# Layer norms centred by one matmul, attention queries in four 64x64 tiles, casts moved to GpSimd

## The edit

The norm's first matmul now has the matrix `centre`, the identity minus the matrix of means, so that its result in PSUM is already x minus its mean. The square and the last product read that bank, and the subtraction goes. Norm weights are multiplied into the weight matrices on the chip, once, and biases are carried through them by one-column matmuls, so that the extra VectorE step of norms 1 and 2 goes. A pair of heads' queries is computed by four matmuls on 64x64 tiles into two banks; ScalarE copies a pair out in four copies of 64 partitions by 512. The casts to bf16 of images 0 to 2 are on GpSimd, those of image 3 stay on VectorE. The places of all stages were set anew. The Gelu table's load is written ahead of the wait for its input.

```diff
-FIRST = {"mean_c": P, "vectors": len(VECTORS), "wq": P, ..., "wk_apart": P}
+FIRST = {"mean_c": P, "centre": P, "vectors": len(VECTORS), "wq": P, ..., "wk_apart": P, "wv_apart": P}
...
-    for h in range(H1):
+    for h in range(0, H1, 2):
         out.append(("queries", b, h))
         if h:
-            out.append(("round_query", b, h - 1))
+            out += [("round_query", b, h - 2), ("round_query", b, h - 1)]
...
-        def z_banks(b):
-            return 4 if b == B - 1 else 2
+        def z_sets(b):
+            return 2 if b == B - 1 else 1
+
+        def z_bank(b, h, half):
+            return R[:, h // 2 % z_sets(b) * 2 + half, :]
...
+            # GpSimd
+            def round_query(b, h):
+                if b == B - 1:
+                    return
+                pool.wait_ge(g["z_copied"], (b * H1 + h) // 2 + 1)
+                if b and h == 0:
+                    pool.wait_ge(g["fin_mm"], b)
+                nc.gpsimd.tensor_copy(z16[:, :, h, :]..., z[:, :, h, :]...).then_inc(g["z_cast"], 1)
...
             # TensorE, norms
-                mm(ln_bank(b, which, i, 0), t["mean_c"], ln_in(b, which, i), ...).then_inc(g["ln_mean"], 1)
+                mm(ln_bank(b, which, i, 0), t["centre"], ln_in(b, which, i), ...).then_inc(g["ln_ctr"], 1)
...
             # TensorE, queries
-                if h >= z_banks(b):
-                    pe.wait_ge(g["z_copied"], b * H1 + h - z_banks(b) + 1)
-                mm(R[:, h % z_banks(b), :], abd[:, h, :], xn, start=True, stop=True).then_inc(g["z_mm"], 1)
+                if h // 2 >= z_sets(b):
+                    pe.wait_ge(g["z_copied"], (b * H1 + h) // 2 - z_sets(b) + 1)
+                for odd in range(2):
+                    for half in range(2):
+                        last = mm(z_bank(b, h, half)[half_rows(odd ^ half), :], abd[half_rows(half), h + odd, half_rows(half)],
+                                  xn[half_rows(half), :], start=True, stop=True)
+                last.then_inc(g["z_mm"], 1)
 
             def tokens(b, r):
 
-                pe.wait_ge(g["z_copied"], b * H1 + H1 - z_banks(b) + 1 + r)
                 if r == 0:
+                    pe.wait_ge(g["z_copied"], (b + 1) * H1 // 2)
...
+            # TensorE, fold
+            def fold_(i):
+                if i == 0:
+                    ...    # five one-column matmuls: wq, wk, wq_apart, wk_apart, wv_apart times ln1_b
+                ...        # later: wfc1 times ln2_b, wproj times the bias of v
...
             # ScalarE
-                A(ln_bufs(b, which, i)["ln_q"], ln_bufs(b, which, i)["ln_d"], ACT.Square).then_inc(g["ln_sq"], 1)
+                A(ln_bufs(b, which, i)["ln_q"], ln_bank(b, which, i, 0), ACT.Square).then_inc(g["ln_sq"], 1)
...
             def fc1(b):
+                nc.scalar.preload_act_table(ACT.Gelu)
                 act.wait_ge(g["fc1_mm"], b + 1)
...
             def queries(b, h):
-                act.wait_ge(g["z_mm"], b * H1 + h + 1)
-                A(z[:, :, h, :], R[:, h % z_banks(b), :].rearrange("p (i q) -> p i q", q=W), ACT.Copy).then_inc(g["z_copied"], 1)
+                act.wait_ge(g["z_mm"], (b * H1 + h) // 2 + 1)
+                for odd in range(2):
+                    for half in range(2):
+                        last = A(z[half_rows(half), :, h + odd, :],
+                                 z_bank(b, h, half)[half_rows(odd ^ half), :].rearrange("p (i q) -> p i q", q=W), ACT.Copy)
+                last.then_inc(g["z_copied"], 1)
...
             # VectorE
-            def ln_mean(b, which, i):
-                ...
-                TT(ln_bufs(b, which, i)["ln_d"], ln_in(b, which, i), ln_bank(b, which, i, 0), ALU.subtract).then_inc(g["ln_ctr"], 1)
+            def fold_(i):
+                dve.wait_ge(g["fold_mm"], i + 1)
+                if i == 0:
+                    nc.vector.tensor_copy(fold[:, 0:5], O[:, 0:5]).then_inc(g["fold_in"], 1)
+                    weights = pack["first"][:, pack["first"].shape[1] - 6 * P:]
+                    TS(weights, weights, v["ln1_w"], None, ALU.mult).then_inc(g["folded"], 1)
+                    return
...
-                TT(ln_dst(b, which, i), buf["ln_d"], buf["ln_r"], ALU.mult).then_inc(g["ln_norm"], 1)
-                if which < 3:
-                    dve.wait_ge(g["ln_norm"], ln_no(b, which, i) + 1)
-                    TS(x_ln[:], ln_dst(b, which), v[f"ln{which}_w"], v[f"ln{which}_b"], ALU.mult, ALU.add).then_inc(g["ln_out"], 1)
+                TT(ln_dst(b, which, i), ln_bank(b, which, i, 0), buf["ln_r"], ALU.mult).then_inc(g["ln_norm"], 1)
```

More of the change, by code:

```diff
@@ L74 @@
 VECTORS = ["ln1_w", "ln1_b", "proj_b", "ln2_w", "ln2_b", "fc1_b", "fc2_b", "attn_b", "gamma", "beta"]
-FIRST = {"mean_c": P, "vectors": len(VECTORS), "wq": P, "wk": P, "wv": P, "wq_apart": P, "wk_apart": P}
+FIRST = {"mean_c": P, "centre": P, "vectors": len(VECTORS), "wq": P, "wk": P, "wv": P, "wq_apart": P, "wk_apart": P, "wv_apart": P}
 REST = {"ident": P, "mean_all": P, "shift_half": P, "den_select": P, "window_mask": UPB * 2 * GK + P,
@@ L117, in window_stages @@
     out = [("keys", b), ("round", b)]
-    for h in range(H1):
+    for h in range(0, H1, 2):
         out.append(("queries", b, h))
         if h:
-            out.append(("round_query", b, h - 1))
-    out += [("tokens", b, 0), ("round_query", b, H1 - 1)] + [("tokens", b, r) for r in range(1, TOKS)]
+            out += [("round_query", b, h - 2), ("round_query", b, h - 1)]
+    out += [("tokens", b, 0), ("round_query", b, H1 - 2), ("round_query", b, H1 - 1)] + [("tokens", b, r) for r in range(1, TOKS)]
     for r in range(STAGES):
@@ L133, in window_stages @@
     return out + unify[-1]
-HEAD = [*layernorm_stages(0, 1), ("project", 0), ("split", 0), ("apart", 0), ("project_v", 0), ("first_max", 0), ("products",),
+HEAD = [("fold", 0), *layernorm_stages(0, 1), ("project", 0), ("split", 0), ("apart", 0), ("project_v", 0), ("first_max", 0), ("products",),
         *(("first_max", i) for i in range(1, QT * 2)), *((n, 0, 0) for n in ("max_neg", "max_rows", "max_parts"))]
@@ L144, in lanes @@
     maxima = [x for b in range(B) for half in range(2) if b or half for x in max_stages(b, half)]
-    rest = [*project_stages(1), *project_stages(2)]
+    rest = [("fold", 1), *project_stages(1), *project_stages(2)]
     for b in range(B - 1):
@@ L156 @@
     "values": [
-        6, 10, 14, 21, 23, 26, 32, 35, 38, 44, 48, 54, 54, 59, 62, 66, 72, 77, 79, 82, 85, 91, 93, 99, 104, 106, 108, 114, 119, 124, 127,
-        131, 136, 139, 144, 146, 150, 155, 157, 164, 171, 175, 175, 182, 185, 188, 192, 195, 201, 202, 207, 211, 216, 219, 222, 227, 230,
-        236, 239, 244, 246, 253, 256, 257,
+        8, 10, 14, 20, 27, 28, 31, 33, 38, 44, 45, 52, 53, 58, 65, 65, 73, 76, 76, 82, 89, 92, 95, 98, 103, 107, 112, 114, 120, 123, 129,
+        130, 134, 140, 147, 147, 153, 153, 159, 166, 168, 170, 173, 179, 185, 188, 188, 194, 197, 204, 208, 213, 213, 220, 224, 229, 232,
+        235, 240, 243, 246, 250, 254, 258,
     ],
     "rest": [
[11 rows of a table removed]
[11 rows of a table added]
     ],
     "last": [
-        263, 267, 269, 270, 272, 273, 274, 276, 276, 277, 277, 277, 278, 278, 278,
+        258, 259, 266, 266, 271, 275, 277, 281, 281, 282, 282, 282, 282, 282, 282,
     ],
     "maxima": [
[9 rows of a table removed]
[9 rows of a table added]
     ],
@@ L232, in build @@
         t["unit_select"] = t["unit_select"][0:M1_ROWS + UQ, :].rearrange("p (u m) -> p u m", u=UPG)
+        fold = sb("fold", [P, 7])
+        q_bias, k_bias, qa_bias, ka_bias, va_bias, fc1_bias, proj_bias = (fold[:, i:i + 1] for i in range(7))
         eps = sb("eps", [P, 1])
@@ L285, in build @@
         last_ln = {n: idle[i // 2][:, i % 2 * HALF + (i // 2) * 2 * HALF:][:, 0:HALF]
-                   for i, n in enumerate(("ln_d", "ln_q", "ln_l", "ln_r"))}
+                   for i, n in enumerate(("ln_q", "ln_l", "ln_r"))}
         xh = sb("xh", [P, HALF])
@@ L324, in build @@
         names = """x0_in first_in x_in rest_in early_in fills pool_fills unit_sel_done abd_mm gbd_mm abd_done
-            ln_mean ln_ctr ln_sq ln_var ln_log ln_rstd ln_norm ln_out
+            ln_ctr ln_sq ln_var ln_log ln_rstd ln_norm
             qk_mm v_mm qk_hi qk_rst qk_mid qk_lo qk_dram qk_in v_copied
-            apart_mm apart_in fmax_mm fmax_red max_mm max_red negmax negmax_t mx_h mx_r mx_m mx_done shift_in
+            fold_mm fold_in folded apart_mm apart_in fmax_mm fmax_red max_mm max_red negmax negmax_t mx_h mx_r mx_m mx_done shift_in
             st_mm exp_done pv_mm o_copied den_mm den_log rden_done den_prod rden_new o_normed proj_mm x1_done
@@ L343, in build @@
         lns = [a for name, *a in timeline if name == "ln_mean"]
-        affine = [a for a in lns if a[1] in (1, 2)]
         def ln_no(b, which, i=0):
@@ L368, in ln_bank @@
             elif which == 4 and i + 1 < unify_parts(b):
-                bank = R[:, 3, :]
+                bank = R[:, 2 + k, :]
             elif which == 4 and b == B - 1:
@@ L383, in ln_dst @@
```

(87 more changed lines are left out.)

## The computation

```python
def reference(x, ...):                       # x: 4 images, 64 channels, 32 x 32
    # layer 0: norm over channels, 4-head attention over 1024 tokens, projection, norm, MLP
    x_ln = layernorm(x over c, ln1_w, ln1_b)             # (x - mu) * rsqrt(var + 1e-5) * w + b
    q, k, v = split(einsum('bhwc,oc->bohw', x_ln, qkv_w))            # 4 heads of 16
    attn = softmax(q k^T / sqrt(16)); x = x + proj_w @ (attn v) + proj_b
    x_ln2 = layernorm(x over c, ln2_w, ln2_b)
    x = x + fc2_w @ gelu(fc1_w @ x_ln2 + fc1_b) + fc2_b
    # layer 1: norm without weights, windowed attention (8 heads of 64, 32 keys back), then a
    # second norm, a batch norm of x @ W.T and a recurrence over the 1024 tokens
    t = t + attn1(norm(t));  t = t + ffn1(norm(t))
    return t
```

## Baseline

| quantity | before |
|---|---|
| time, median of three | 521.78 us |
| time of the profiled execution | 517.36 us |
| span in its trace | 515.4 us |
| TensorE (PE) busy | 446.7 us (87%) |
| VectorE (DVE) busy | 323.5 us (63%) |
| ScalarE (ACT) busy | 285.3 us (55%) |
| GpSimd (POOL) busy | 14.5 us (3%) |
| chain that ended last, by engine | PE 63%, DVE 14%, ACT 12%, DMA 6%, issue 2% |
| mean granted TensorE clock | 0.961 of full speed |

### Its profile

How to read it: one execution, slowest core, us unless ns; L and a number is a source line. 1 busy time by engine, 2 the same in 40 slices (tenths; PEclk the granted TensorE clock), 3 DMA queues, 4 the chain that set the end, 5 groups by cost and what they waited for, 6 DMA issues and landing times.

```text
span 515.4 us, 7862 instructions
## 1 busy us (share of the span) xinstructions
PE 446.7 (87%) x3244; PEld 174.2 (34%) x3244; DVE 323.5 (63%) x576; ACT 285.3 (55%) x475; POOL 14.5 (3%) x18
## 2 busy tenths in 40 slices
PE   7887989999999788987999999998987668985884
PEld 2422223232234332222344432222433113542583
DVE  2596979899898358786897456742432634523414
ACT  2402856667773563666774775788456364081342
POOL 8200000000000000000000000000000000000000
PEclk9955999999999999999999999999999999998997
DMA  7470270008100000045000000000000000000003
GB/s 294 113 122 1 51 135 2 0 2 159 27 0 3 1 2 2 0 95 91 0 1 4 1 0 2 2 1 1 1 3 0 1 0 0 3 1 2 0 1 83
DMA packets 7476, 15.54 MB, mean 30 GB/s; under 512 B 1424, under 2 KB 4496, under 8 KB 7312
## 3 DMA queue, kind: packets, MB, share of 16 engines
q1 hardware_dynamic: 7440, 15.04, 13.2%
HBM read 10.74 MB, written 4.19 MB: 29 GB/s over the span
## 4 chain that ended last, share of the span: by engine, by line
PE 63%; DVE 14%; ACT 12%; DMA 6%; issue 2%; SPq 1%; DVEq 0%; ACTq 0%
PE banks L672 8%; PE banks L659 7%; PE banks L639 7%; PE banks L720 6%; DMA KX<-qk_scratch 4%; DVE part_max L1090 3%; PE banks L790 3%; PE banks L817 3%; PE banks L583 3%; ACT probs L959 3%; PE banks L591 3%; PE banks L829 2%; ACT rlog L990 2%; DMA qk_scratch<-qk_part 2%; PE banks L804 2%
## 5 line engine op out<-in xcount | busy, mean ns | idle before, releaser
L959 ACT ACTIVATE probs<-banks 128x512 f32<-128x512 f32 x256 | 140.6, 598 | 97.3 <-PE banks L659 86.5
L1095 DVE TENSOR_REDUCE part_max<-banks 128x1 f32<-128x512 f32 x224 | 141.7, 683 | 25.3 <-PE banks L639 24.7
L659 PE MATMUL banks<-QX,KX 99*128 99x512 bf16 x256 | 88.4, 387 | 1.6 <-issue 0.8
L639 PE MATMUL banks<-KX,QX 96*128 96x512 bf16 x224 | 71.6, 391 | 5.6 <-DMA KX<-qk_scratch 5.1
L672 PE MATMUL banks<-probs,VT 128*32 128x512 f32 x512 | 67.8, 604 | 2.3 <-ACT probs L959 2.2
L659 PEld LDWEIGHTS banks<-QX,KX 99*128 99x128 bf16 x256 | 23.4, 98 | 65.7 <-issue 20.0
L1209 DVE TENSOR_TENSOR zs<-banks,rden 128x512 f32<-128x512 f32 x28 | 18.0, 686 | 40.1 <-PE banks L817 31.0
L639 PEld LDWEIGHTS banks<-KX,QX 96*128 96x128 bf16 x224 | 20.0, 99 | 59.1 <-DVE part_max L1095 18.8
L983 ACT ACTIVATE p<-banks 128x1024 f32<-128x1024 f32 x16 | 16.4, 1024 | 31.1 <-PE banks L790 31.1
L720 PE MATMUL banks<-xp,abd 128*128 128x512 f32 x64 | 29.8, 603 | 2.0 <-DVE xp L1062 2.0
L922 ACT ACTIVATE ln_q<-ln_d 128x512 f32<-128x512 f32 (+2 forms) x15 | 9.0, 600 | 32.3 <-DVE ln_d L1055 32.3
(11 more groups left out here) (172 smaller groups left out, 544.6 us busy)
## 6 DMA issues: line engine op xcount, KB each, us to landing
qk_scratch<-qk_part SPq DMA_DIRECT2D x8, 384.0 KB, 4.5
zs<-early SPq DMA_DIRECT2D x1, 2048.0 KB, 9.6
QX<-qk_scratch SPq DMA_DIRECT2D x4, 384.0 KB, 5.0
KX<-qk_scratch SPq DMA_DIRECT2D x4, 384.0 KB, 6.9
QX<-qk_scratch SPq DMA_DIRECT2D x4, 256.0 KB, 7.6
KX<-qk_scratch SPq DMA_DIRECT2D x4, 256.0 KB, 8.6
result<-probs SPq DMA_DIRECT2D x2, 512.0 KB, 5.2
s_rest<-rest SPq DMA_DIRECT2D x1, 882.0 KB, 12.9
```

The lines of the kernel that those rows point to most:

```text
L639: mm(ring["max_piece", b, half, i], QX[b % 2][0:KQ, half, h, nt * P:(nt + 1) * P], KX[b % 2][0:KQ, kh, h, :], start=True, stop=True).then_ ...
L659: mm(ring["scores", b, u, h], KX[b % 2][:, j // QT, h, j % QT * P:(j % QT + 1) * P], QX[b % 2][:, half, h, :], start=True, stop=True).then ...
L959: A(probs[:, u % 2, h, :], ring["scores", b, u, h], ACT.Exp, scale=HD ** -0.5).then_inc(g["exp_done"], 1)
L1095: nc.vector.tensor_reduce(part_max[:, row, kh:kh + 1], ring["max_piece", b, half, i], AX_X, ALU.max).then_inc(g["max_red"], 1)
```

## Expected

TensorE was taken to set the pace from about 100 to 400 us. The terms, -11.3 + 4 + 3.4 - 3.4 - 0.8 - 1 = -9.1 us from 521.78, plus a little more, gave about 511 us, range 502 to 520.

## On the chip

Slower: a run takes 3.3% more time than it did.

The changed kernel is slower: 535.59 us, the median of 10 executions (530.64 to 541.25), against 524.78 us for the kernel before on the same chips (515.74 to 527.23). No execution of one lies in the range of the other. Some executions of every kernel are slow, with a lower granted clock, and ratios leave them out: here the ratio is 1.033 (95% interval 1.024 to 1.042), where the medians of all executions give 1.021. The profiled execution of the changed kernel took 539.85 us (span 537.9 us, mean granted clock 0.937), where most others had spans of 528.7 to 536.3 us; the profile of the kernel before has a clock of 0.961. So the difference of the two totals isn't used; single stages are compared, with the clock beside them.

What follows compares the result with a forecast made beforehand.

Steps and rivals of the forecast that it cites:

- What leaves TensorE comes off the time almost whole: From about 100 to 400 us: TensorE sets the pace, so cheaper queries of images 0 to 2 save 11.3 us.
- The bursts hold back the exponentials; 4 us given back: Images 0 to 2: ScalarE's query copies, 14.3 us more in 2.4 us bursts, delay the exponentials, costing 4 us.
- The rival that the forecast named: Query stage: copy bursts and single bank set stall TensorE 24 us, not 4, near 531 us; over 2% slower had 0.06.
- Image 3: 3.4 us more: Image 3's queries: 0.95 us of matmuls, then sixteen 0.6 us copies before the token matmuls, 10.5 us against 7.14.
- The norms save 5.2 us: Norms: 3.4 us less in image 3, 0.8 us at the program's head, some 1 us from images 1 and 2.
- The term for the head of the program: Program start: the first norm saves 1.3 us and folding costs about 0.5 us, counted as 0.8 us saved.
- New places may add a little: All stages: the freer VectorE and new places may add a little gain beyond the summed 9.1 us.

## Afterwards

### Why the prediction was wrong

The forecast was 511 us, 2% faster. The kernel became slower: 535.6 against 524.8 us in the medians, a ratio of 1.033. The main cause is the new query form: four 64x64 tiles for a pair of heads, copied out in four half copies, so that ScalarE takes 2.4 us for a pair that takes TensorE 1.09 us. The rest of the loss comes with the new places. Three comparisons show this. With image 3's queries alone put back to the old form the kernel took 526.5 us in place of 535.6 us (ratios 1.016 and 1.033, whose intervals overlap a little): about half of the loss as measured. With every other instruction of the change kept and the stages at their old places, the new query form took 544.4 us and the old one 524.2 us (ratios 1.046 and 1.0015 to the kernel before), about 23 us by the ratios. And with the old query form in all images the new places took 530.1 us and the old ones 524.2 us (1.024 and 1.0015, intervals apart).

The parts, as ratios: the norm part alone is 0.9935. Adding the casts on GpSimd and the paired stages gives 1.0015 (intervals overlap, so this step isn't shown). Adding the new query form gives 1.046. Moving the stages to the new places brings it back to 1.033, the change as measured. Where the time is lost is seen from when image 3's first query matmul starts, in one profile of each kernel (us):

| kernel | clock | start of image 3's queries | to its windows | from there to the end |
|---|---|---|---|---|
| before | 0.961 | 430.6 | 9.4 | 75.4 |
| norm part alone | 0.967 | 430.3 | 9.4 | 74.6 |
| changed, old query form, old places | 0.948 | 431.6 | 9.7 | 78.2 |
| changed, old places | 0.908 | 454.8 | 14.5 | 79.8 |
| changed, old query form | 0.970 | 438.6 | 9.7 | 73.5 |
| changed, image 3 in the old form | 0.958 | 437.7 | 9.7 | 75.2 |
| changed | 0.937 | 442.7 | 14.4 | 80.7 |
| changed, dummy matmuls in image 3 | 0.941 | 442.3 | 14.7 | 81.3 |

The last three kernels have the same instructions up to image 3's queries, so a start can differ by 5 us from one execution to another. Beyond that: at the new places every kernel starts image 3's queries 7 to 12 us later than before, whichever form images 0 to 2 have; the tiles then add about 5 us in image 3. Behind that stretch the kernels with tiles in image 3 are slower too, but each of their profiles has the lower clock, so whether the tiles bring that isn't shown.

**"What leaves TensorE comes off the time almost whole."** This is the step that failed. It took TensorE's busy share (49.28 of 50 us between 250 and 300 us) for a limit that holds in every stage from 100 to 400 us. TensorE did lose work: its query matmuls of images 0 to 2 fell from 22.7 to 13.1 us (11.3 us less was forecast, 9.6 us came). But inside the query stage the saving only moved the limit to ScalarE, with 2.4 us of copies for each pair against 1.09 us of matmuls. At the old places the stage of image 2 went from 7.4 us of unbroken matmuls to 16.2 us of matmuls and copies in turn. At the new places, where other images' work lies between, the tiles in images 0 to 2 changed little: with the old form in image 3, image 3's queries start at 437.7 us with them and at 438.6 us without them.

**"The bursts hold back the exponentials; 4 us given back."** The copies' 591 ns and the 2.4 us bursts were right; the wait was put on the wrong engine. It is TensorE that waits for the copies, 12.8 us in total in the changed kernel (6.1 us of it in images 0 to 2) and 23.1 us at the old places (16.4 us of it), a term that the kernel before doesn't have among its waits. One reason for images 0 to 2 is the single set of two banks, which stops the next pair until the last copy is done: at the old places the stage takes 16.2 us in image 2 and 10.9 us in image 3, which has two sets. No run gave images 0 to 2 a second set. The rival that the forecast named (2 us for each of twelve pairs, for a time near 531 us) had this mechanism and was the nearer one, but its size is reached only at the old places; that its time lies close to the measured one is in part luck, since it has nothing for image 3 or the places. The mechanism could have been read from the schedule: before, one head's matmul ran beside the other head's copy; after, `z_sets` of 1 forbids it.

**"Image 3: 3.4 us more."** Up to the token matmuls this was nearly right: from the first query matmul 7.1 us became 10.9 us, 3.8 us more. The clock was left out. TensorE worked in pieces of 1 to 2 us between waits, then idled 3.76 us; it was at half clock for the token matmuls, which took 3.45 us in place of 1.97 us, and the stretch up to the windows is 14.4 us in place of 9.4 us. With image 3's queries alone in the old form the kernel was 9 us under the change. Dummy matmuls in these waits kept the clock full, brought the token matmuls back to 1.97 us and left the total at 536.5 us, so the copies' own time is what counts there; it was not shown what sets the half-clock spells further on.

**"The norms save 5.2 us."** Right in direction; alone they measured 0.65%, 3.4 us. The term for the head of the program missed: in place of 0.8 us saved, the first projection starts 3.0 us later. The changed kernel's chain there, and below it two lines of the kernel before:

```profile
5.83 0.55 PE banks L868 x2
6.38 0.43 PE banks L869 x2
6.81 1.36 PE banks L871 x6
8.17 2.01 PE banks L600 x2
10.18 2.13 PE banks L585 x5
12.31 1.27 PE banks L608 x2
...
15.82 0.67 PE banks L617
```

```profile
5.37 2.06 PE banks L583 x2
...
12.83 1.12 PE banks L598 x2
```

The larger first load lands 0.5 us later, and the fold's one-column matmuls (L868 to L871) put 2.3 us ahead of the norm's first matmul (L600). And the five dummy matmuls (L585) that keep the clock up stood beside the subtraction and the square, 1.5 us in all; with the subtraction gone they take 2.13 us on the path by themselves. Five such dummies stand in image 3's third norm too, which took 6.9 us in the changed kernel, partly at half clock, and 5.2 us with the norm part alone, where it took 5.8 us before.

**"New places may add a little."** This was counted as a gain, and it is the second term that failed. With the new query form the new places seem to help, 1.046 (1.038 to 1.054) to 1.033 (1.024 to 1.042): images 0 to 2's queries lie among other work, and TensorE waits 6.1 us for their copies in place of 16.4 us. With the old query form they hurt: 1.024 (1.012 to 1.036) in place of 1.0015 (0.994 to 1.009). Which of the moved stages costs this was not shown. Why the kernel with all queries in the old form (530.1 us) isn't below the one with image 3's alone (526.5 us) stays open; their intervals overlap.

### What to carry to other kernels

Before counting a saving on the busiest engine, look at the stage in which it falls: divide the stage's time for each step among its engines, and ask which is next. Packing these matmuls into four tiles scatters each result over halves of two banks, and the engine that copies it out by halves pays double: here a copy of 64 partitions took as long as one of 128. When work is grouped into larger units over the same banks, check that production and emptying still overlap; an order of stages has to be timed with the form that it is for, as here the same places hurt one form and seem to help the other.

### What the runs showed of the hardware

- A ScalarE copy of 64 partitions by 512 f32 took 591 ns, of 128 partitions 597 ns. The Trainium skill, page "ScalarE: Activation LUTs", section "What ACT_TABLE_LOAD costs", gives 186 ns and 0.833 ns for each element for an ACTIVATE with immediate scale and bias on a tile of 128 partitions. As an estimate by that page, 512 columns would be 0.61 us; the traces come within 4% of it, with either number of partitions.
- Two executions of the kernel before had spans of 515.6 us at a mean granted clock of 0.961 and 527.3 us at 0.937. The kernel with the tiles at the old places had clocks of 0.908 to 0.937 in five executions, where fourteen of the kernel before on the same chip had 0.936 to 0.964.
- The granted clock fell to half after TensorE had worked 1.09 us, idled 2.52 us and worked 1.09 us (the tiles at the old places, image 2). In image 3 of the changed kernel it fell at the end of a wait of 3.76 us, and it stayed full through that stage when dummy matmuls filled the waits.
- Multiplying 128x768 weights by a column on VectorE took 3.69 us at the start of the program, while the same operation on 128x256 took 0.35 us later. A GpSimd memset ran beside the first from 4.6 to 11.7 us. The multiplication was not on the chain that ended last, and no run took the memset away, so the link is not shown.
